# First frequency column of layer 0: normalised and depth-transformed inside the forward stage

## The chip, the cores and the metric

The kernel runs on all 8 NeuronCores of one Trainium2 chip. A core works for itself: it holds the whole input and writes its eighth of the output. The metric is the device time in microseconds (us) of the slowest core. The kernel before takes 856.94 us, the median of three runs (855.61 to 857.45).

## The reference, cut to what matters

Four layers follow one another, each of the form x = x + layer(group-norm(x)). Only layer 0 is touched here:

```python
X = jnp.fft.rfftn(x, s=(127, 127, 127), axes=(0, 1, 2), norm='ortho')   # x: 64 x 64 x 64 x 32, normalised
oc1 = jnp.einsum('dhwi,iodhw->dhwo', X[:m1, :m2, :m3, :], w1s)           # and three more corners, 16 modes each way
...
y = jnp.fft.irfftn(out_ft, s=(fft_d, fft_h, fft_w), axes=(0, 1, 2), norm='ortho')
return y[:d, :h, :w, :]

def _gn(v, G=16, eps=1e-5):
    ...
    return ((g - m) / jnp.sqrt(s + eps)).reshape(v.shape)
```

The transform is linear, so the kernel transforms the raw x over height and width, and normalises afterwards: it takes mean x (transform of a box) from each mode and multiplies by the reciprocal root of the variance.

## The kernel before

Layer 0 has two stages, each a block of its own, and every engine of the core must be through one before any starts the next.

The forward stage (`phase_forward`) reads 32 pairs of images of x, transforms them over height (L470) and width (L481), keeps statistics, and writes the spectra to the tile `modes`. At its end 32 chunks are turned from pair-major to depth-major: TensorE transposes a chunk (`turn_chunk`, four transposes, L510) into a bank of `RING`, seven PSUM banks, and ScalarE (even chunks) and VectorE (odd chunks) put it back into `modes` (`put_back`, L317 and L277). Chunks 2j and 2j+1 make row j, one of 16 frequencies of height. While that runs, VectorE works out variance and mean (L426, L446) and GpSimd takes the root (`pow`, L382), 32 elements a partition.

The depth stage (`phase_depth`) goes over the 16 frequencies of width, kw. Per kw:

- `normalise` (L589 mean times box, twice L596 subtract, L599 multiply) in two halves of eight rows. For kw 0 and 1 VectorE does one half and GpSimd the other; from kw 2 on GpSimd does both. Two tiles `SZ` are cleared once (L729 on VectorE, L654 on GpSimd).
- `transform` (L754): TensorE's transform over depth, in four quads of four rows each, into the PSUM tile `P_d`.
- `operands`: ScalarE (L666) and VectorE (L730 for kw 0, L734 later) copy it to `SZ`, eight copies each.
- `products` (L780): four halves u per kw, each with 2 MB of layer 0's weights from HBM; VectorE multiplies by a mask and adds up (L699, L704), and TensorE transforms back (`back`, L794).

The weights are 64 halves. Halves 0 to 6 are loaded during the forward stage. Half u from 7 on goes to a ring of five buffers, and SyncE's queue issues it (L222) only when an earlier half's products are done: half 7 waits for half 0, half 8 for half 1, half 12 for half 7. `transform(kw + 1)` stands in TensorE's order after the first product half of tile t = 2 kw, so `transform(1)` stands between the products of halves 0 and 1.

Layers 1 to 3 (`phase_images`) follow in a third block.

Of the kernel before, what the change touches and what calls it, by code (L numbers as in the profile page):

```python
# [21 lines left out]
C = 32  # L22
# [139 lines left out]
class ForwardStats:  # L162
# [4 lines left out]
    def __init__(self, pl, l0, psum):  # L167
# [4 lines left out]
        self.spread_var, self.mhalf = pl.sb("spread_var", [128, G]), pl.sb("mhalf", [128, C])  # L172
        self.ve = pl.sb("ve", [128, C])
# [10 lines left out]
class Layer0:  # L184
# [6 lines left out]
    def __init__(self, nc, ctx, once, weights):  # L191
# [41 lines left out]
def phase_forward(nc, x, consts, l0):  # L233
# [5 lines left out]
    with ExitStack() as ctx:  # L239
# [6 lines left out]
        rows = [pl.sb(f"rows{p}", [128, G, 2, KHP * PAIR]) for p in range(2)]  # L246
# [5 lines left out]
        P_z = [[pl.ps(f"pz{p}{part}") for part in range(2)] for p in range(2)]  # L252
# [5 lines left out]
        s_order, s_order_act = pl.sem("order"), pl.sem("order_act")  # L258
        s_t, s_back = pl.sem("t"), {e: pl.sem(f"back_{e}") for e in ("act", "dve")}
# [9 lines left out]
        RING = [*P_h, *P_z[0], *P_z[1]]  # L269
# [99 lines left out]
        def _(pool):  # L369
# [10 lines left out]
            pool.wait_ge(st.s_mh, 1)  # L380
            pool.wait_ge(st.s_ve, 1)
            pool.tensor_tensor(l0.rstd[:], st.ve[:], st.mhalf[:], ALU.pow).then_inc(st.s_root, 1)  # L382

        @block.vector
        def _(dve):
# [43 lines left out]
            for s in range(NP + 1):  # L429
# [8 lines left out]
                if s in VAR_AT:  # L438
# [7 lines left out]
            dve.tensor_scalar(st.ve[:].rearrange("p (a c g) -> p a c g", a=2, c=2), st.spread_var[:].rearrange("p (a g) -> p a g", a=2)  # L446
                              .unsqueeze(2).broadcast_to([128, 2, 2, 8]), 1.0 / (2 * W), EPS, ALU.mult, ALU.add).then_inc(st.s_ve, 1)
            over_pairs(l0.mean, st.own_mean).then_inc(st.s_spread, 1)
            for c in range(5, CHUNKS, 2):
                put_back(dve, "dve", dve.tensor_copy, c)  # L450

        @block.tensor
        def _(pe):
# [63 lines left out]
            for s in range(NP + 1):  # L517
# [12 lines left out]
                if s < NP:  # L530
                    over_h(s, 1)
                    over_h(s, 2)
            pe.wait_ge(s_z, 2 * NP)
            for c in range(CHUNKS):
                turn_chunk(c)
                if c == 1:
                    spreads(3)


def phase_depth(nc, l0, keep, images_dram):  # L540
# [3 lines left out]
    with ExitStack() as ctx:  # L544
# [5 lines left out]
        SZ = [pl.sb(f"sz{p}", [128, 4, 8, 4, 2, 8]) for p in range(2)]  # L550
# [4 lines left out]
        P_d = pl.ps("pd", 2 * 512)  # L555
        P_m = [pl.ps(f"pm{p}", 2 * 512) for p in range(2)]
        P_y = [pl.ps(f"py{p}") for p in range(2)]
        s_zero = [pl.sem(f"zero{p}") for p in range(2)]
        s_f, s_mm, s_cross = pl.sem("f"), pl.sem("mm"), pl.sem("cross")
        s_box, s_centred, s_scaled = [{e: pl.sem(f"{name}_{e}") for e in ("dve", "pool")} for name in ("box", "centred", "scaled")]  # L560
# [6 lines left out]
        banks = P_d[:].rearrange("p (kh rq n m) -> p kh rq n m", kh=8, rq=4, m=8)  # L567
# [18 lines left out]
        def normalise(eng, e, at, kw, half, scratch):  # L586

            rows = by_depth[:, half * 8:half * 8 + 8, :, :, :, kw]
            eng.tensor_tensor(scratch.rearrange("p (j g) r -> p j g r", g=G),  # L589
                              l0.mean[:].unsqueeze(1).unsqueeze(3).broadcast_to([128, 8, G, 2]),  # L590
                              l0.box[:, kw, half * 8:half * 8 + 8].unsqueeze(2).broadcast_to([128, 8, G, 2]),
                              ALU.mult).then_inc(s_box[e], 1)
            eng.wait_ge(s_box[e], at + 1)
# [1481 lines left out]
```

## Time and profile before

| | |
|---|---|
| median of three runs | 856.94 us |
| profiled execution, its own time | 859.96 us |
| its span on the slowest core (core 6) | 858.2 us |
| spans of the eight cores | 845.8 to 858.2 us |
| TensorE busy | 636.4 us (74%) |
| VectorE busy | 539.4 us (63%) |
| ScalarE busy | 280.5 us (33%) |
| GpSimd busy | 279.5 us (33%) |
| HBM read | 183.22 MB |

How to read it: PE is TensorE's matmuls, PEld its weight loads, DVE is VectorE, ACT ScalarE, POOL GpSimd, SPq the queue of SyncE that issues transfers. A row of the timeline gives start in us, length in us, engine, line, operation, output and inputs, shapes, the number of instructions merged, and in brackets the idle time of the engine before it with what ended it. A float32 matmul of the program appears as several instructions. A row of the groups gives the count, then busy us and mean ns of one, then idle us and what ended most of it. A row of the windows gives the stretch and its length, then for PE, PEld, DVE, ACT and POOL the busy us with the count, then the granted clock of TensorE (1.00 is 2.4 GHz, 0.50 is 1.2 GHz), the busy share of the 16 DMA engines, and GB/s.

### The profile page before, as it was taken

The page shows a single profiled execution, that of the slowest core. Times are in us where ns is not written, and L with a number is a line of the kernel's source. Part 1 is how long each engine was busy: PE and PEld are TensorE (multiplying, and loading weights), DVE is VectorE, ACT ScalarE, POOL GpSimd, SP SyncE. Part 2 cuts the span into 40 slices and gives each one's busy share as a digit, 9 for nine tenths or more (in the row PEclk, how much of TensorE's full clock was granted, in tenths as well). Part 3 has the DMA queues.
Part 4 walks back from the last instruction along what each step waited for, and adds up shares of the span by engine and source line. Part 5 has one row for each costly group of instructions (what it writes and reads, how often), then busy time and mean ns, then how long its engine had stood idle before and what let it go on. Part 6 is the DMA issues. An engine that isn't in the chain of part 4 may idle for free. (4 is left out here: it accounts for less than half of the span.)

```text
span 858.2 us, 20966 instructions; the slowest of 8 cores (845.8 to 858.2 us)
## 1 busy us (share of the span) xinstructions
PE 636.4 (74%) x8935; PEld 420.1 (49%) x8935; DVE 539.4 (63%) x1084; ACT 280.5 (33%) x467; POOL 279.5 (33%) x300
## 2 busy tenths in 40 slices
PE   8878788779556676657766655647899989999667
PEld 4666676746424343334434323335245443457566
DVE  2987777888725466566655486415888788744214
ACT  3555454421301110111111011003768666743111
POOL 5898884596999000000000000005322224110000
PEclk9999998879956776786677778757899999999788
DMA  8999998349999999999999999445493335543543
GB/s 262 324 338 338 334 310 299 98 171 324 299 326 340 337 339 340 347 339 331 342 341 344 336 337 338 173 126 169 113 228 101 104 79 144 153 126 91 110 148 150
DMA packets 47000, 211.31 MB, mean 246 GB/s; under 512 B 16488, under 2 KB 27080, under 8 KB 33468
## 3 DMA queue, kind: packets, MB, share of 16 engines
q1 hardware_dynamic: 39462, 199.83, 71.6%
q0 software_dynamic: 2528, 6.25, 2.7%
q10 hardware_dynamic: 4918, 3.89, 1.6%
q8 instruction: 71, 1.16, 0.5%
q14 instruction: 21, 0.17, 0.1%
HBM read 183.22 MB, written 9.44 MB: 225 GB/s over the span
## 5 line engine op out<-in xcount | busy, mean ns | idle before, releaser
L780 PE MATMUL B_pm<-L_w,B_sz 128*32 128x256 f32 x1984 | 169.3, 501 | 123.7 <-DMA L_w<-in_L_conv_w 120.6
L780 PEld LDWEIGHTS B_pm<-L_w,B_sz 128*32 128x32 f32 x1984 | 75.3, 136 | 199.9 <-issue 95.5
L699 DVE TENSOR_TENSOR B_cross<-B_pm,L_diag 128x1024 f32<-128x1024 f32 x63 | 77.2, 1225 | 127.0 <-PE B_pm L780 125.4
L666 ACT ACTIVATE B_sz<-B_pd 32x256 f32<-32x256 f32 x128 | 47.8, 374 | 223.0 <-PE B_pd L754 220.3
L582 POOL DMA_DIRECT2D K_im<-B_y x2 | 1.4, 683 | 281.1 <-ACT B_y L666 281.1
L470 PE MATMUL A_ph<-A_fh,L_once 128*64 128x68 f32 x2048 | 75.2, 230 | 20.7 <-issue 13.3
L470 PEld LDWEIGHTS A_ph<-A_fh,L_once 128*64 128x64 f32 x2048 | 72.7, 142 | 28.6 <-issue 15.2
L704 DVE TENSOR_REDUCE B_r<-B_cross 128x128 f32<-128x1024 f32 x63 | 76.9, 1220 | 2.2
L379 POOL COPY L_once<-L_w 128x768 f32<-128x768 f32 (+2 forms) x60 | 71.6, 1240 | 9.9 <-DMA L_w<-in_x 5.7
L1383 ACT ACTIVATE C_square<-C_wk,K_shut 128x2048 f32<-128x2048 f32 x32 | 63.2, 1995 | 7.5 <-DVE C_wk L1532 6.2
L754 PEld LDWEIGHTS B_pd<-L_fd,L_modes 64*128 64x128 f32 x512 | 57.5, 308 | 16.1 <-issue 16.1
L754 PE MATMUL B_pd<-L_fd,L_modes 64*128 64x128 f32 x512 | 60.6, 399 | 5.4 <-DVE L_modes L599 5.4
L1768 PE MATMUL C_pu<-C_square,K_cb 128*32 128x512 f32 x384 | 53.3, 626 | 12.2 <-DVE C_ub L1545 11.4
L734 DVE COPY B_sz<-B_pd 32x256 f32<-32x256 f32 x120 | 50.8, 423 | 17.7 <-PE B_pd L754 14.4
L317 ACT ACTIVATE A_rows<-A_ph 128x340 f32<-128x340 f32 (+1 forms) x96 | 44.6, 482 | 37.9 <-PE A_ph L470 37.3
L391 DVE BATCH_NORM_STATS2 A_bn<-L_w 128x6 f32<-128x256 f32 x160 | 54.0, 410 | 0.0
L1775 PE MATMUL C_pf<-C_square,K_ca 128*32 128x512 f32 x384 | 52.7, 617 | 0.0
L379 POOL COPY L_once<-L_once 128x768 f32<-128x768 f32 (+2 forms) x36 | 42.9, 1245 | 12.7 <-DMA L_once<-in_x 12.0
L666 ACT ACTIVATE B_y<-B_py 128x128 f32<-128x128 f32 x32 | 8.9, 277 | 114.2 <-PE B_py L794 113.9
L481 PE MATMUL A_pz<-A_rows,A_fw 128*64 128x272 f32 x256 | 40.8, 434 | 4.9 <-issue 3.8
L596 POOL TENSOR_TENSOR L_modes<-L_modes,B_part 128x256 f32<-128x256 f32 x60 | 43.3, 743 | 2.4
L1532 DVE TENSOR_SCALAR C_wk<-C_copies,K_low,K_high 128x2048 f32<-128x2048 f32 x32 | 43.9, 1401 | 0.0
(196 smaller groups left out, 968.1 us busy)
## 6 DMA issues: line engine op xcount, KB each, us to landing
L_w<-in_L_conv_w SPq DMA_DIRECT2D x56, 2048.0 KB, 27.5
L_w<-in_x SPq DMA_DIRECT2D x20, 1024.0 KB, 16.7
L_once<-in_x SPq DMA_DIRECT2D x12, 1024.0 KB, 14.4
L_w<-in_L_conv_w SPq DMA_DIRECT2D x20, 512.0 KB, 15.1
C_copies<-C_xt SPq DMA_DIRECT2D x40, 128.0 KB, 4.1
L_once<-in_L_conv_w SPq DMA_DIRECT2D x8, 512.0 KB, 9.5
C_four<-in_x_own SPq DMA_DIRECT2D x4, 1024.0 KB, 10.2
C_copies<-in_L_conv_W SPq DMA_DIRECT2D x2, 2048.0 KB, 9.2
```

Source lines behind the costliest of these rows:

```text
L379: pool.tensor_copy(XN[n % 2][:, 2 * lo:2 * hi], by_channel[:, 2 * lo:2 * hi]).then_inc(s_order, 1)
L391: ins = dve.bn_stats(st.bn[:, s, pair, :], by_group[:, :, pair])
L470: ins = pe.matmul(P_h[b][c2 * 64:c2 * 64 + 64, (g - lo) * width:(g - lo + 1) * width], XN[n % 2][:, 2 * g + c2], fh[:, :], start=True, sto ...
L666: return act.activation(dst, src, ACT.Copy)
L699: dve.tensor_tensor(cross[:], P_m[half][:, :].rearrange("p (n b) -> p n b", b=8), l0.diag[:].unsqueeze(1).broadcast_to([128, 128, 8]), ALU ...
L704: dve.tensor_reduce(R[t % 2][:, 2 * half:2 * half + 2].rearrange("p k s o -> p (k s o)"), cross[:], AX_X, ALU.add).then_inc(s_r, 1)
L734: operands(dve, lambda d, s: dve.tensor_copy(d, s), 1, t // 2 + 1)
L754: ins = pe.matmul(P_d[:, kg * 128:kg * 128 + 128], by_depth[rows, 4 * quad:4 * quad + 4, :, :, :, kw, ri] .rearrange("p j a c g -> p (j a ...
L780: ins = pe.matmul(P_m[half][kg * 32:kg * 32 + 32, at:at + 256], SZ[kw % 2][:, 2 * half + k2, hh * 4 + kg, 2 * s:2 * s + 2] .rearrange("p r ...
L1383: act.activation(QK[n % 4], WK[n % 3], ACT.Square, bias=shut[:, n % KG:n % KG + 1]).then_inc(s_q, 1)
L1768: ins = pe.matmul(PU[w4 * C:w4 * C + C, :], CB[:, g], QK[n % 4][:, w4 * 512:w4 * 512 + 512], start=(g == 0), stop=(g == KG - 1), tile_posi ...
L1775: ins = pe.matmul(PF[w4 * C:w4 * C + C, :], CA[:, g], QK[n % 4][:, w4 * 512:w4 * 512 + 512], start=(g == 0), stop=(g == KG - 1), tile_posi ...
```

## The change

- Normalising and depth-transforming kw = 0 moves from the start of the depth stage to the end of the forward stage. `normalise_first` works in blocks of rows: GpSimd does rows 0-3, 4-7, 8-11, 12-13 and 14, VectorE does row 15. The mean times box of all 16 rows is made once, in one GpSimd instruction. TensorE does quad 0 after chunk 21, quad 1 after chunk 25, quad 2 after chunk 31, and quad 3 last (`depth_of`). Then it waits for its own last matmul, and the block ends.
- The depth transform's PSUM tile (two banks) now belongs to both stages. `RING` shrinks from seven banks to five.
- The root is taken of 16 elements instead of 32, and a copy on GpSimd spreads it to 32.
- `SZ[0]` lies in the memory of `rows` and is cleared by GpSimd before the root, once the last width transform has read `rows`.
- All of kw = 1 is now normalised by GpSimd, at the start of the depth stage, after it has cleared `SZ[1]`. `transform(1)` and its operand copies move from tile t = 0 to t = 1. From kw = 2 on the places are the old ones.
- VectorE does no normalising in the depth stage.

The diff, cut to its core:

```diff
-        self.spread_var, self.mhalf = pl.sb("spread_var", [128, G]), pl.sb("mhalf", [128, C])
-        self.ve = pl.sb("ve", [128, C])
+        self.spread_var, self.mhalf = pl.sb("spread_var", [128, G]), pl.sb("mhalf", [128, G])
+        self.ve, self.root = pl.sb("ve", [128, G]), pl.sb("root", [128, G])
...
+        self.s_zero = [pl.sem(f"zero{p}") for p in range(2)]
...
+        self.shared = pl.sb("shared", [128, 2 * G * 2 * KHP * PAIR])
+        self.sz0 = self.shared[:, 0:2048].rearrange("p (k n f q m) -> p k n f q m", k=4, n=8, f=4, q=2)
+        self.pd = pl.ps("pd", 2 * 512)
+
+    def over_depth(self, pe, by_depth, kw, quad):
+
+        for ri in range(2):
+            for sign in range(2):
+                rows, kg = slice(sign * 64, sign * 64 + 64), sign * 4 + quad
+                ins = pe.matmul(self.pd[:, kg * 128:kg * 128 + 128],
+                                by_depth[rows, 4 * quad:4 * quad + 4, :, :, :, kw, ri]
+                                .rearrange("p j a c g -> p (j a c g)"), self.fd[rows, ri],
+                                start=(ri == 0), stop=(ri == 1), tile_position=(sign * 64, 0))
+        return ins
...
-        rows = [pl.sb(f"rows{p}", [128, G, 2, KHP * PAIR]) for p in range(2)]
+        rows = [half.rearrange("p (g r f) -> p g r f", g=G, r=2)
+                for half in (l0.shared[:, 0:G * 2 * KHP * PAIR], l0.shared[:, G * 2 * KHP * PAIR:])]
...
-        P_z = [[pl.ps(f"pz{p}{part}") for part in range(2)] for p in range(2)]
+        P_z = [[pl.ps(f"pz0{part}")[:, :] for part in range(2)], [l0.pd[:, part * 512:part * 512 + 512] for part in range(2)]]
...
-        RING = [*P_h, *P_z[0], *P_z[1]]
+        RING = [*[bank[:, :] for bank in P_h], *P_z[0]]
+        DEPTH_AFTER = {21: 0, 25: 1, 31: 2}
+        first = st.bn[:].rearrange("p n a s -> p (n a s)")[:, 0:2 * M * G].rearrange("p (j g r) -> p j g r", j=M, r=2)
...
+                 RING[c % len(RING)].rearrange("p (g n q) -> p n g q", g=4, n=4)).then_inc(s_back[e], 1)
+
+        def normalise_first(eng, e, at, js):
+
+            for back in s_back.values():
+                eng.wait_ge(back, js.stop)
+            rows_of = by_depth[:, js, :, :, :, 0]
+            for c2 in range(2):
+                ours = rows_of[:, :, :, c2].rearrange("p j a g r -> p (j a) g r")
+                eng.tensor_tensor(ours, ours, first[:, js].rearrange("p j (a g) r -> p (j a) g r", a=2),
+                                  ALU.subtract).then_inc(s_less[e], 1)
+            eng.wait_ge(s_less[e], 2 * at + 2)
+            each = rows_of.rearrange("p j a c g r -> p j (a c g) r")
+            eng.tensor_tensor(each, each, l0.rstd[:].unsqueeze(1).unsqueeze(3).broadcast_to([128, js.stop - js.start, C, 2]),
+                              ALU.mult).then_inc(s_done[e], 1)
...
             pool.wait_ge(st.s_mh, 1)
+            pool.wait_ge(s_w, NP)
+            pool.memset(l0.sz0, 0.0).then_inc(l0.s_zero[0], 1)
             pool.wait_ge(st.s_ve, 1)
-            pool.tensor_tensor(l0.rstd[:], st.ve[:], st.mhalf[:], ALU.pow).then_inc(st.s_root, 1)
+            pool.tensor_tensor(st.root[:], st.ve[:], st.mhalf[:], ALU.pow).then_inc(st.s_root, 1)
+            pool.wait_ge(st.s_root, 1)
+            pool.tensor_copy(l0.rstd[:].rearrange("p (a c g) -> p a c g", a=2, c=2),
+                             st.root[:].rearrange("p (a g) -> p a g", a=2).unsqueeze(2).broadcast_to([128, 2, 2, 8])
+                             ).then_inc(s_wide, 1)
+            pool.wait_ge(st.s_pvar, NP // st.BATCH)
+            pool.wait_ge(l0.tables_in, 16 * 4)
+            pool.wait_ge(st.s_spread, 2)
+            pool.tensor_tensor(first, l0.mean[:].unsqueeze(1).unsqueeze(3).broadcast_to([128, M, G, 2]),
+                               l0.box[:, 0].unsqueeze(2).broadcast_to([128, M, G, 2]), ALU.mult).then_inc(s_box, 1)
+            pool.wait_ge(s_wide, 1)
+            pool.wait_ge(s_box, 1)
+            for at, js in enumerate((slice(0, 4), slice(4, 8), slice(8, 12), slice(12, 14), slice(14, 15))):
+                normalise_first(pool, "pool", at, js)
...
-            dve.tensor_scalar(st.ve[:].rearrange("p (a c g) -> p a c g", a=2, c=2), st.spread_var[:].rearrange("p (a g) -> p a g", a=2)
-                              .unsqueeze(2).broadcast_to([128, 2, 2, 8]), 1.0 / (2 * W), EPS, ALU.mult, ALU.add).then_inc(st.s_ve, 1)
+            dve.tensor_scalar(st.ve[:], st.spread_var[:], 1.0 / (2 * W), EPS, ALU.mult, ALU.add).then_inc(st.s_ve, 1)
...
+            dve.wait_ge(s_wide, 1)
+            dve.wait_ge(s_box, 1)
+            normalise_first(dve, "dve", 0, slice(15, 16))
...
+            def depth_of(quad):
+
+                pe.wait_ge(s_done["pool"], min(quad + 1, 3) + 2 * (quad // 3))
+                if quad == 3:
+                    pe.wait_ge(s_done["dve"], 1)
+                return l0.over_depth(pe, by_depth, 0, quad)
+
             pe.wait_ge(s_z, 2 * NP)
+            pe.wait_ge(l0.tables_in, 16 * 4)
             for c in range(CHUNKS):
                 turn_chunk(c)
                 if c == 1:
                     spreads(3)
+                if c in DEPTH_AFTER:
+                    depth_of(DEPTH_AFTER[c])
+            depth_of(3).then_inc(s_d, 1)
+            pe.wait_ge(s_d, 1)
...
-        SZ = [pl.sb(f"sz{p}", [128, 4, 8, 4, 2, 8]) for p in range(2)]
+        SZ = [l0.sz0, pl.sb("sz1", [128, 4, 8, 4, 2, 8])[:]]
...
+        NEXT_AT = {1: 1} | {2 * kw - 2: kw for kw in range(2, KW)}
...
-        def normalise(eng, e, at, kw, half, scratch):
...
+        def normalise(pool, kw, half):
...
+        def operands(eng, copy, share, kw):
+
+            if kw >= 1:
+                eng.wait_ge(s_f, kw)
             if kw < 2:
-                eng.wait_ge(s_scaled[("dve", "pool")[half]], kw + 1)
-            else:
-                eng.wait_ge(s_scaled["pool"], 2 * kw - 2 + half + 1)
-
...
-            pool.wait_ge(l0.tables_in, 16 * 4)
-            for kw in range(2):
-                normalise(pool, "pool", kw, kw, 1, part[:])
-                if kw == 0:
-                    pool.memset(SZ[1][:], 0.0).then_inc(s_zero[1], 1)
-            for kw in range(2, KW):
+            pool.memset(SZ[1], 0.0).then_inc(l0.s_zero[1], 1)
+            for kw in range(1, KW):
                 for half in range(2):
-                    normalise(pool, "pool", 2 * kw - 2 + half, kw, half, part[:])
+                    normalise(pool, kw, half)
...
-                if t % 2 == 0 and t // 2 + 1 < KW:
-                    operands(act, copy, 0, t // 2 + 1)
+                if t in NEXT_AT:
+                    operands(act, copy, 0, NEXT_AT[t])
...
-            dve.wait_ge(l0.tables_in, 16 * 4)
-            scratch = cross[:].rearrange("p n b -> p (n b)")[:, 0:256].rearrange("p (n r) -> p n r", r=2)
-            for kw in range(2):
-                normalise(dve, "dve", kw, kw, 0, scratch)
-                if kw == 0:
-                    dve.memset(SZ[0][:], 0.0).then_inc(s_zero[0], 1)
...
-                if kw >= 1:
-                    for e in range(2):
-                        pe.wait_ge(s_keep[e], 8 * kw)
+                for e in range(2):
+                    pe.wait_ge(s_keep[e], 8 * kw)
                 for quad in range(M // 4):
                     if quad % 2 == 0:
-                        normalised(pe, kw, quad // 2)
-                    for ri in range(2):
-                        for sign in range(2):
-                            rows, kg = slice(sign * 64, sign * 64 + 64), sign * 4 + quad
-                            ins = pe.matmul(P_d[:, kg * 128:kg * 128 + 128],
-                                            by_depth[rows, 4 * quad:4 * quad + 4, :, :, :, kw, ri]
-                                            .rearrange("p j a c g -> p (j a c g)"), l0.fd[rows, ri],
-                                            start=(ri == 0), stop=(ri == 1), tile_position=(sign * 64, 0))
+                        pe.wait_ge(s_scaled, 2 * (kw - 1) + quad // 2 + 1)
+                    ins = l0.over_depth(pe, by_depth, kw, quad)
                 ins.then_inc(s_f, 1)
...
-            pe.wait_ge(l0.tables_in, 16 * 4)
-            transform(0)
             for t in range(TILES):
                 products(t, 0)
-                if t % 2 == 0 and t // 2 + 1 < KW:
-                    transform(t // 2 + 1)
+                if t in NEXT_AT:
+                    transform(NEXT_AT[t])
```

## Rows read from the trace of the kernel before

**Rows 1.** Costliest groups of the page: the products of the depth stage

```profile
L780 PE MATMUL B_pm<-L_w,B_sz 128*32 128x256 f32 x1984 | 169.3, 501 | 123.7 <-DMA L_w<-in_L_conv_w 120.6
```

**Rows 2.** Windows of core 6 around the hand-over, and 100 us of the depth stage

```profile
160.00:170.00 10.00, 4.59 (x42) 4.38 (x42) 8.29 (x10) 3.59 (x6) 4.45 (x5) 0.92 0.00 0
170.00:180.00 10.00, 6.88 (x64) 4.94 (x64) 8.19 (x13) 2.99 (x8) 9.61 (x11) 0.50 0.00 0
180.00:190.00 10.00, 7.72 (x100) 5.57 (x96) 7.98 (x12) 3.00 (x8) 9.53 (x13) 0.90 0.70 257
...
300.00:400.00 100.00, 65.46 (x686) 39.01 (x680) 64.23 (x112) 14.17 (x40) 0.00 (x0) 0.75 1.00 341
```

**Rows 3.** Line 222, the ring's weight loads, on cores 0, 3 and 6

```profile
L222 SPq DMA_DIRECT2D L_w<-in_L_conv_w x56: 327/328/737, 174.9 to 514.0; - x56
...
L222 SPq DMA_DIRECT2D L_w<-in_L_conv_w x56: 327/328/579, 178.1 to 518.3; - x56
...
L222 SPq DMA_DIRECT2D L_w<-in_L_conv_w x56: 327/328/1073, 180.5 to 521.5; - x56
```

**Rows 4.** Timeline of core 6, TensorE, from the last transposes into the depth stage

```profile
155.40 0.86 PEld L510 LDWEIGHTS A_pz<-A_ident,L_modes 128*128 128x128 f32 x8 [0.22 <-DVE L_modes L277]
...
163.76 0.60 PE L510 MATMUL A_pz<-A_ident,L_modes 128*128 128x128 f32 x4
169.77 3.89 PE L754 MATMUL B_pd<-L_fd,L_modes 64*128 64x128 f32 x32 [5.41 <-DVE L_modes L599]
176.78 3.64 PE L780 MATMUL B_pm<-L_w,B_sz 128*32 128x256 f32 x32 [3.12 <-ACT B_sz L666]
...
184.06 3.66 PE L780 MATMUL B_pm<-L_w,B_sz 128*32 128x256 f32 x64
190.34 0.71 PE L794 MATMUL B_py<-B_r,L_ed 128*128 128x128 f32 x4 [2.62 <-DVE B_r L704]
190.99 3.66 PE L780 MATMUL B_pm<-L_w,B_sz 128*32 128x256 f32 x64
...
204.58 0.71 PE L794 MATMUL B_py<-B_r,L_ed 128*128 128x128 f32 x4 [1.99 <-DVE B_r L704]
205.22 5.35 PE L780 MATMUL B_pm<-L_w,B_sz 128*32 128x256 f32 x64
```

**Rows 5.** Timeline of core 6, VectorE, over the hand-over

```profile
153.63 0.18 DVE L446 TENSOR_SCALAR A_ve<-A_spread_var 128x32 f32<-128x32 f32 x1
...
155.26 1.28 DVE L277 COPY L_modes<-A_ph 128x512 f32<-128x512 f32 x2
...
164.40 0.69 DVE L277 COPY L_modes<-A_pz 128x512 f32<-128x512 f32 x1 [0.18 <-PE A_pz L510]
...
170.00 1.76 DVE L729 MEMSET B_sz<- 128x2048 f32 x1 [0.38 <-issue]
...
174.91 3.60 DVE L730 COPY B_sz<-B_pd 32x256 f32<-32x256 f32 x8
```

**Rows 6.** Timeline of core 6, GpSimd, over the hand-over

```profile
153.96 5.45 POOL L382 TENSOR_TENSOR L_rstd<-A_ve,A_mhalf 128x32 f32<-128x32 f32 x1 [15.76 <-DVE A_ve L446]
...
170.78 1.73 POOL L589 TENSOR_TENSOR B_part<-L_mean,L_box 128x256 f32<-128x256 f32 x1
```

**Rows 7.** Groups of GpSimd, by shape, from 175 to 280 us

```profile
L596 POOL TENSOR_TENSOR L_modes<-L_modes,B_part 128x256 f32<-128x256 f32 x56 | 39.9, 734 | 2.2
L599 POOL TENSOR_TENSOR L_modes<-L_modes,L_rstd 128x512 f32<-128x512 f32 x29 | 34.3, 1183 | 2.3
L589 POOL TENSOR_TENSOR B_part<-L_mean,L_box 128x256 f32<-128x256 f32 x28 | 17.3, 618 | 0.0
```

**Rows 8.** Groups of GpSimd, by shape, whole span: the root of two elements

```profile
L1305 POOL TENSOR_TENSOR C_rs_ch<-C_ve_ch,C_mhalf 128x2 f32<-128x2 f32 x4 | 7.3, 1828 | 65.2 <-DVE C_ve_ch L1491 65.2
```

**Rows 9.** Spans and mean granted clock of cores 3 and 6

```profile
core 3: 845.8 us, clock 0.871
...
core 6: 858.2 us, clock 0.837
```

More of the change, by code:

```diff
@@ L258, in phase_forward @@
         s_order, s_order_act = pl.sem("order"), pl.sem("order_act")
+        s_wide, s_box, s_d = pl.sem("wide"), pl.sem("box"), pl.sem("d")
+        s_less, s_done = [{e: pl.sem(f"{name}_{e}") for e in ("dve", "pool")} for name in ("less", "done")]
         s_t, s_back = pl.sem("t"), {e: pl.sem(f"back_{e}") for e in ("act", "dve")}
@@ L554, in phase_depth @@
         Y = [(pl, Places(nc, ctx, "B", side="right"))[p].sb(f"y{p}", [128, 2, 4, 4, C]) for p in range(2)]
-        P_d = pl.ps("pd", 2 * 512)
         P_m = [pl.ps(f"pm{p}", 2 * 512) for p in range(2)]
         P_y = [pl.ps(f"py{p}") for p in range(2)]
-        s_zero = [pl.sem(f"zero{p}") for p in range(2)]
         s_f, s_mm, s_cross = pl.sem("f"), pl.sem("mm"), pl.sem("cross")
-        s_box, s_centred, s_scaled = [{e: pl.sem(f"{name}_{e}") for e in ("dve", "pool")} for name in ("box", "centred", "scaled")]
+        s_box, s_centred, s_scaled = pl.sem("box"), pl.sem("centred"), pl.sem("scaled")
         s_r, s_b, s_y = pl.sem("r"), pl.sem("b"), pl.sem("y")
@@ L566, in phase_depth @@
         by_depth = l0.by_depth()
-        banks = P_d[:].rearrange("p (kh rq n m) -> p kh rq n m", kh=8, rq=4, m=8)
+        NEXT_AT = {1: 1} | {2 * kw - 2: kw for kw in range(2, KW)}
+        banks = l0.pd[:].rearrange("p (kh rq n m) -> p kh rq n m", kh=8, rq=4, m=8)
         dst = images_dram.rearrange("g d r e (w f) -> w g (d r) e f", w=KW // 4)
@@ L584, in first_rows @@
                               ).then_inc(sem, 16)
-        def normalise(eng, e, at, kw, half, scratch):
+        def normalise(pool, kw, half):
+            at, scratch = 2 * (kw - 1) + half, part[:]
             rows = by_depth[:, half * 8:half * 8 + 8, :, :, :, kw]
[L589 to L593, printed above, removed]
+            pool.tensor_tensor(scratch.rearrange("p (j g) r -> p j g r", g=G),
+                               l0.mean[:].unsqueeze(1).unsqueeze(3).broadcast_to([128, 8, G, 2]),
+                               l0.box[:, kw, half * 8:half * 8 + 8].unsqueeze(2).broadcast_to([128, 8, G, 2]),
+                               ALU.mult).then_inc(s_box, 1)
+            pool.wait_ge(s_box, at + 1)
@@ L601, in normalised @@
-        def normalised(eng, kw, half):
+            pool.tensor_tensor(each, each, l0.rstd[:].unsqueeze(1).unsqueeze(3).broadcast_to([128, 8, C, 2]), ALU.mult).then_inc(s_scaled, 1)
+        def operands(eng, copy, share, kw):
+            if kw >= 1:
+                eng.wait_ge(s_f, kw)
             if kw < 2:
-                eng.wait_ge(s_scaled[("dve", "pool")[half]], kw + 1)
-            else:
-                eng.wait_ge(s_scaled["pool"], 2 * kw - 2 + half + 1)
-        def operands(eng, copy, share, kw):
-            eng.wait_ge(s_f, kw + 1)
-            if kw < 2:
-                eng.wait_ge(s_zero[kw], 1)
+                eng.wait_ge(l0.s_zero[kw], 1)
```

10 lines of the change are left out of this document (4 added, 6 removed).

## The prediction

> **What bounds the kernel now.** I read the costliest groups first. The products of the depth stage waited 120.6 us for weights [rows 1], far more than for anything else, so transfers bound that stage. The windows say where this begins: 300 to 400 us has the 16 DMA engines busy at 1.00 and 341 GB/s, while 160 to 180 us has them at 0.00 [rows 2]. The seven halves loaded ahead have landed by then, and the ring may only be refilled when the first products are done.
>
> So the question is when the stream of the ring's 56 whole loads starts, and whether its length depends on the start. It hardly does: from the first issue to the last it is 339.1 us on core 0 (514.0 - 174.9), 340.2 on core 3 and 341.0 on core 6 [rows 3]. Core 0 starts 5.6 us before core 6 and issues its last load 7.5 us before it. A load every 341.0 / 55 = 6.2 us is the pace, and the start is the only part that this change can move.
>
> The timeline of core 6 then gives the path to the start [rows 4, 5]. The last transposes end at 164.36 (163.76 + 0.60), VectorE's last copy at 165.09. Normalising, depth transform, operand copies and the first products follow one another: 169.77 the transform, 174.91 VectorE's copies, 176.78 the products of half 0, which end at 180.42, and the first load is issued at 180.47. From the last copy to the first load that is 15.4 us, with the DMA engines idle.
>
> **The change part by part**, on core 6.
>
> The ring of banks. With seven banks chunk 12 waited for the copy of chunk 5: TensorE resumed at 155.40, as VectorE finished it [rows 4]. VectorE is late there because it has just made mean and variance, and then catches up, two copies in 1.28 us [rows 5]. With five banks chunk 10 waits for that same copy, so the rest runs two chunks later. Chunks 12 to 31 took from 155.40 to 164.36, 0.45 each; two are +0.9. After that five banks do: a copy takes 0.69 us and starts 0.04 us after its pair is turned [rows 5], which is less than the 0.9 us that the next pair takes, and three more banks wait behind it. If that cover were gone the price would be some 0.1 us a pair; I take none.
>
> The interposed quads. The transform of kw = 0 took 3.89 us, 0.97 a quad, at 1.2 GHz, and it hardly shortens at the upper clock. Two quads stand before the last transposes: +1.9. So these end at 164.36 + 0.9 + 1.9 = 167.2. The third quad runs to 168.1, under the last copies and the last normalising, and is hidden.
>
> GpSimd's chain must keep ahead of the quads. Clearing `SZ[0]` (some 1.8 us, by VectorE's 1.76 [rows 5]) falls before 153.96, when GpSimd sat idle for 15.76 us [rows 6]: it costs nothing. Then:
> - The root of 32 elements took 5.45 us, of 2 elements 1.83 [rows 6, 8]. For 16 the line between them gives 1.83 + 14 x 0.121 = 3.5. Bounds: 2.7 (in proportion to the elements) and 5.45 (no gain). I take 3.5: done at 157.5.
> - The spreading copy of 32 elements: 0.2, an estimate from VectorE's 0.18 for as many [rows 5].
> - Mean times box, 512 elements in one: between 2 x 0.62 and the 1.18 of the multiply of that size [rows 7]; 1.2. Done at 158.9.
> - A block of four rows has half the elements of the old half: two subtracts and a multiply, half of 2 x 0.73 + 1.18 [rows 7], so 1.3, and 0.15 between them: 1.45. The upper bound is the undivided price, 2.65. I take 1.45, since 0.62 for 256 and 1.18 for 512 elements are nearly in proportion. Blocks end at 160.4 and 161.9; the third must wait for row 11 and ends near 164.8.
>
> Chunks 10 to 21 end at 155.4 + 12 x 0.45 = 160.8, and quad 0 needs the block of 160.4: met by 0.4 us. Quad 1 comes at 163.5 against 161.9, quad 2 at 167.2 against 164.8. No stall, but the first is tight.
>
> The tail. The last pair's copies end at 167.9. VectorE then normalises row 15 in three operations of 32 to 64 elements, each near the 0.18 us of [rows 5]: 0.6 with the waits. GpSimd's blocks of rows 12-13 and 14 (0.9 and 0.8 by the same proportions, with a floor of some 0.15 an instruction) start at 166.2 and end about 168.0. Quad 3 runs 168.5 to 169.5. Between the old stages 0.3 us passed (165.09 to VectorE's next start at 165.41). So the depth stage begins at 169.8, where the old transform of kw = 0 ended at 173.66.
>
> The operand copies. In the old order VectorE's four first copies began at 174.91, behind its normalising of kw = 1, and the products at 176.78: 1.85 us, though ScalarE was free from 173.7. Now nothing stands ahead of them: products at 169.8 + 1.85 = 171.7. This is a second gain, 174.91 - 173.66 = 1.25 us.
>
> The products of half 0. They took 3.64 us for 32 instructions at a granted clock of 0.50 (170 to 180 us, [rows 2]), against 3.66 for 64 at 184.06 [rows 4]. So they take 1.8 to 3.6. Before them TensorE was idle for 5.4 and 3.1 us with 3.9 of work between; now it is idle for 0.4 and 2.2 us. Gaps like the second go both ways: after 2.62 us the 64 instructions took 3.66, after 1.99 they took 5.35, partly at 1.2 GHz [rows 4]. I take 3.2. First load: 171.7 + 3.2 + 0.05 = 174.9, against 180.47: 5.5 us earlier, with 5.1 and 6.9 for the two levels.
>
> The moved `transform(1)`. GpSimd clears `SZ[1]` (1.8 us) and normalises kw = 1 alone, two halves of 0.62 + 2 x 0.73 + 1.18 + 0.1 = 3.4 us [rows 7]: from 169.8 to 178.4. TensorE gets there after three products, near 178 to 179. Queued behind it are `back(0)` and the products of halves 3 and 4, and behind those ScalarE's and VectorE's copies. SyncE needs half 3's products before the loads of halves 7, 8 and 9 have run out, 3 x 6.2 us after 174.9: 193. Half 3 comes near 186. So it is free, and some 7 us of delay would still be. The products of half 7, which free the first buffer again, were done about 207 to 209; VectorE has one normalising less and TensorE one transform less in that stage, so they move by at least as much as the stream. No transfer is added or moved on any queue; SyncE's own order is as it was.
>
> One rule speaks against putting this work beside the transposes. GpSimd's mean times box at 170.78 took 1.73 us instead of 0.62 and ended 0.75 after VectorE's clearing did (171.76) [rows 5 to 7]. The Trainium skill (SBUF — State Buffer, section "SBUF: two separate sides") says that VectorE and GpSimd share a port pair as an exclusive lock; a VectorE operation with two inputs in SBUF, or in a two-port mode, shuts GpSimd out for its whole length. By that rule the copies out of PSUM (one input) should leave GpSimd alone. If they did lock, each of a block's three instructions could wait for a copy of 0.69, and a block would cost 1.45 + 2.1 = 3.55; what that gives is in the second rival.
>
> **The sum.** 180.47 - 174.9 = 5.5 us off the start of the stream, so off its end and the end of the kernel. Against the profiled execution's own 859.96 us (its span 858.2 and 1.8 around it) that gives 854.4; it ran 3.0 over the median. Against the median: 856.94 - 5.5 = 851.4.
>
> **The rivals.**
> - *TensorE stays at 2.4 GHz over the hand-over, chance 0.20.* Half 0's products take 1.8: gain 6.9, 850.0. For it: the transposes and quads now run nearly without a gap. Against it: the 1.99 us gap above.
> - *GpSimd is the bound, chance 0.16.* The root takes 5.45 and blocks cost 2.65: blocks end at 163.5, 166.1 and 168.8, and the two small ones near 171.3. Quad 3 ends 2.9 us later: gain 2.6, 854.3. Blocks of 3.55 behind a root of 3.5 end at 158.9 + 3 x 3.55 = 169.5, and the two small ones, when no copy is left to wait for, at 171.2: the same time (0.04 of the 0.16). For it: only 0.4 us of slack at quad 0, and the 1.73 us of [rows 6]. Against it: the proportion of the prices.
> - *The gain is lost in the refill or the load of half 0 waits for something else, chance 0.10.* The hand-over shrinks, but the first five issues don't come fast enough, or the eight cores, all earlier, read no faster together. It needs over 7 us of delay in `transform(1)`, or a stream longer than the 339 to 341 us that the cores show [rows 3]. Time 856.3.
> - *Slower, by the third block, chance 0.06.* From the last load of the 56 to the end of its span core 3 needs 327.5 us and core 6 336.7 [rows 3, 9], at clocks of 0.871 and 0.837 for the span. The slowest core sets the time, and where the load on TensorE's clock falls among cores may change. This decides from 5.5 + 1.7 = 7.2 us on top of core 6's 336.7; a spread of 9.2 us exists, but core 6 is already at its upper end. Time 859.
> - The forecast itself: 0.48.
>
> **How the numbers follow.** The likeliest is 851.4. About 0.2% (1.7 us) is what a measurement of this kernel can tell from no change. Faster by more: the forecast, the first and the second rival hold 0.84, less 0.02 for a GpSimd chain later than both its bounds: 0.82. Within: 0.11, the third rival and a little of the second. Slower: 0.07, the last rival and a little of the third. The range goes down to 849.2, the rival at 2.4 GHz and 0.8 for the draw of the medians, and up to 855.2, GpSimd's 854.3 and 0.9 for the same; beyond it lie the last two rivals, 0.16, and some 0.04 below.
>
> **What would show each step.** The first issue of L222 on the slowest core some 5.5 us nearer to the last over-width transform, and the stretch with DMA at 0.00 shorter by as much. The transposes ending 2.8 us later, with no idle time of TensorE ahead of quad 0 put down to GpSimd. The root near 3.5 us. Products of half 0 within 2 us of the stage's start. The length from first to last L222 at 339 to 341. The forecast is wrong if GpSimd releases the quads, if waits for weights grow by what the hand-over saves, or if the third block differs by more than 2 us on the slowest core.

## The result, and the profile after

The changed kernel took 853.13 us, the median of twelve runs, against 858.63 for the kernel before on the same chip. The ratio is 0.9937, 95% interval 0.9912 to 0.9961: 5.4 us faster, between 3.3 and 7.6. Two repeats gave 0.9945 (0.9924 to 0.9966) and 0.9943 (0.9916 to 0.9969), so about 5 us. Some executions of either kernel are a few per cent longer, with a lower clock on the cores of one or both dies; ratios and eight-core means leave these out, medians don't.

A second measure is used below beside the slowest core: the **eight-core mean**, the spans of all eight cores averaged over the executions of a timing. It repeats better: 843.8, 843.3 and 843.4 us in the three timings of the changed kernel, and 849.1, 850.0 and 849.4 in three of the kernel before. Beside the kernel before, the two repeats are 5.7 us shorter by it (95% interval 1.1 either way) and 6.0 (1.4 either way).

The profiled execution took 852.73 us, and its slowest core is core 1, span 850.9. TensorE's timeline there, from the last transposes on, answers to [rows 4]:

```profile
149.43 1.09 PE L561 MATMUL A_ph<-A_ident,L_modes 128*128 128x128 f32 x8 [1.36 <-DVE L_modes L450]
...
155.43 1.53 PE L561 MATMUL A_ph<-A_ident,L_modes 128*128 128x128 f32 x12 [0.85 <-DVE L_modes L297]
...
160.82 1.15 PE L219 MATMUL L_pd<-L_fd,L_modes 64*128 64x128 f32 x8
...
163.79 1.15 PE L219 MATMUL L_pd<-L_fd,L_modes 64*128 64x128 f32 x8
...
166.68 1.04 PE L561 MATMUL A_ph<-A_ident,L_modes 128*128 128x128 f32 x8
...
167.64 1.15 PE L219 MATMUL L_pd<-L_fd,L_modes 64*128 64x128 f32 x8
...
169.33 1.15 PE L219 MATMUL L_pd<-L_fd,L_modes 64*128 64x128 f32 x8 [0.54 <-DVE L_modes L311]
...
172.91 7.28 PE L820 MATMUL B_pm<-L_w,L_shared 128*32 128x256 f32 x80 [2.43 <-DVE L_shared L777]
```

The new wait at 155.43 is the five banks'. The first three quads start without a wait. Quad 3 waits 0.54 us for VectorE's last normalising, the products 2.43 for the operand copies.

VectorE's and then GpSimd's rows of the same core's timeline answer to [rows 5, 6]:

```profile
167.75 0.69 DVE L297 COPY L_modes<-A_ph 128x512 f32<-128x512 f32 x1 [0.18 <-PE A_ph L561]
168.58 0.35 DVE L307 TENSOR_TENSOR L_modes<-L_modes,A_bn 128x32 f32<-128x32 f32 x2
168.96 0.23 DVE L311 TENSOR_TENSOR L_modes<-L_modes,L_rstd 128x64 f32<-128x64 f32 x1
171.05 3.60 DVE L777 COPY L_shared<-L_pd 32x256 f32<-32x256 f32 x8 [1.86 <-PEq L254]
...
153.92 2.93 POOL L418 TENSOR_TENSOR A_root<-A_ve,A_mhalf 128x16 f32<-128x16 f32 x1 [3.91 <-DVE A_ve L495]
156.91 0.21 POOL L420 COPY L_rstd<-A_root 128x32 f32<-128x32 f32 x1
157.08 1.06 POOL L426 TENSOR_TENSOR A_bn<-L_mean,L_box 128x512 f32<-128x512 f32 x1
158.27 0.89 POOL L307 TENSOR_TENSOR L_modes<-L_modes,A_bn 128x128 f32<-128x128 f32 x2
159.23 0.68 POOL L311 TENSOR_TENSOR L_modes<-L_modes,L_rstd 128x256 f32<-128x256 f32 x1
```

GpSimd's first block is ready at 159.91, 0.91 us before quad 0 starts. The windows of core 1 answer to [rows 2]:

```profile
160.00:170.00 10.00, 9.46 (x79) 8.55 (x78) 5.42 (x10) 4.19 (x7) 4.86 (x12) 1.00 0.01 2
170.00:180.00 10.00, 7.57 (x86) 4.30 (x88) 6.43 (x11) 2.99 (x8) 8.68 (x10) 0.66 0.14 49
180.00:190.00 10.00, 10.00 (x130) 7.57 (x122) 9.18 (x14) 3.27 (x9) 9.53 (x13) 1.00 0.99 302
300.00:400.00 100.00, 64.65 (x672) 38.60 (x672) 64.86 (x112) 14.17 (x40) 0.00 (x0) 0.78 1.00 340
```

The pace of the stream is as before (1.00, 340 GB/s), and between 180 and 190 us the DMA engines are busy at 0.99 where they were at 0.70 on core 6 before.

Cores reach the hand-over at different times (first transpose from 145.9 to 152.9 us here), so absolute starts compare badly. What compares is the **start distance**: from the first transpose to the issue of the ring's first load. It repeats within 0.1 us where TensorE's clock is the same. On core 0 of the kernel before, and on core 1 after, TensorE's first transposes and SyncE's first ring load:

```profile
143.85 1.09 PE L510 MATMUL A_ph<-A_ident,L_modes 128*128 128x128 f32 x8 [1.36 <-DVE L_modes L401]
...
174.93 16.25 SPq L222 DMA_DIRECT2D L_w<-in_L_conv_w  x5
```

```profile
176.61 28.29 SPq L237 DMA_DIRECT2D L_w<-in_L_conv_w  x6
```

That is 174.93 - 143.85 = 31.08, and 176.61 - 149.43 = 27.18. On cores whose first eight transpose instructions took 1.09 us (the comparable cores of what follows) it was 30.71 to 31.10 us before (six cores, median 31.0) and 26.47 to 27.22 after (six cores, median 27.17). So the load starts 3.9 us earlier, not 5.5. Over all eight cores the mean is 31.4 before and 27.4 after, the same difference nearly.

### The profile page after: what moved, and what is told of

Read it like the earlier page. It is cut to its first block and busy times, and to the rows that moved or that the text cites. A ratio compares the mean times of both kernels' runs of the same rounds, so it can differ in the third digit from the quotient of the medians.

```text
span 850.9 us, 20987 instructions; the slowest of 8 cores (836.7 to 850.9 us)
## 1 busy us (share of the span) xinstructions
PE 635.6 (75%) x8935; PEld 418.0 (49%) x8935; DVE 531.8 (62%) x1078; ACT 280.6 (33%) x467; POOL 286.2 (34%) x318
## 3 DMA queue, kind: packets, MB, share of 16 engines
q10 hardware_dynamic: 4918, 3.89, 1.5%
## 5 line engine op out<-in xcount | busy, mean ns | idle before, releaser
L820 PE MATMUL B_pm<-L_w,B_sz 128*32 128x256 f32 x960 | 85.5, 516 | 67.5 <-DMA L_w<-in_L_conv_w 67.5
L820 PE MATMUL B_pm<-L_w,L_shared 128*32 128x256 f32 x1024 | 85.1, 492 | 55.0 <-DMA L_w<-in_L_conv_w 52.6
L820 PEld LDWEIGHTS B_pm<-L_w,B_sz 128*32 128x32 f32 x960 | 37.2, 139 | 106.3 <-issue 53.9
L820 PEld LDWEIGHTS B_pm<-L_w,L_shared 128*32 128x32 f32 x1024 | 39.0, 135 | 93.0 <-issue 44.2
L219 PEld LDWEIGHTS L_pd<-L_fd,L_modes 64*128 64x128 f32 x512 | 57.7, 308 | 11.3 <-issue 10.6
L719 ACT ACTIVATE B_sz<-L_pd 32x256 f32<-32x256 f32 x64 | 23.9, 374 | 119.0 <-PE L_pd L219 117.6
L219 PE MATMUL L_pd<-L_fd,L_modes 64*128 64x128 f32 x512 | 61.3, 395 | 0.5 <-DVE L_modes L311 0.5
L351 ACT ACTIVATE L_shared<-A_ph 128x340 f32<-128x340 f32 (+1 forms) x96 | 44.8, 483 | 41.1 <-PE A_ph L521 40.5
L719 ACT ACTIVATE L_shared<-L_pd 32x256 f32<-32x256 f32 x64 | 23.9, 374 | 95.8 <-PE L_pd L219 91.7
```

What stands on the lines that cost most here:

```text
L219: ins = pe.matmul(self.pd[:, kg * 128:kg * 128 + 128], by_depth[rows, 4 * quad:4 * quad + 4, :, :, :, kw, ri] .rearrange("p j a c g -> p ( ...
L719: return act.activation(dst, src, ACT.Copy)
L820: ins = pe.matmul(P_m[half][kg * 32:kg * 32 + 32, at:at + 256], SZ[kw % 2][:, 2 * half + k2, hh * 4 + kg, 2 * s:2 * s + 2] .rearrange("p r ...
```

## The experiments

**The changed kernel again, twice.**

> The changed kernel once more, timed beside the kernel before. I measure the start distance: from the first transpose (its start) to the issue of the ring's first load, on cores whose first eight transpose instructions took 1.09 us; it is 31.0 us before and 27.2 after. Theory 1 (start): the end moves one for one with the first load, so the ratio is 1 - 3.9/857 = 0.9955. Theory 2 (stage): something behind the start was gained as well, VectorE's freed time or the moved transform shortening the stream, and the ratio stays at 0.9935 or below.

> The changed kernel again, beside the two: its ratio to the kernel before has been 0.9937 and 0.9945. Theory 1 alone (start distance 3.9 us less) wants 0.9955; with the refill's 0.1 MB more in the first 62 us of the stream (0.3 us), 0.9951.

Measured: 0.9945 and 0.9943, start distances of 26.9 and 27.2 in the median. These ratios lie between the two theories, and their intervals hold both 0.9955 and 0.9935. The eight-core mean decides it: 5.7 us less within 1.1 and 6.0 within 1.4, where the start alone gives 3.9. So some 2 us more than the start distance were gained, and theory 1 is not the whole of it. They weren't gained ahead of the first transpose, which starts at 147.2 us in the mean of the cores before and at 148.1, 147.8 and 149.5 in the three profiles after. The mean over the eight cores of the stretch from the first to the last ring load is 339.7 us before and 337.7, 337.7 and 337.1 after, but 338.0 in the kernel before with five banks, and it varies from 331.4 to 343.0 among the cores after. So where those 2 us lie is not shown.

**Is the end moved one for one with the start?** A delay on GpSimd ahead of quad 3:

```diff
             for at, js in enumerate((slice(0, 4), slice(4, 8), slice(8, 12), slice(12, 14), slice(14, 15))):
                 normalise_first(pool, "pool", at, js)
+            for n in range(18):
+                pool.memset(warm[:], 1.0).then_inc(s_late, 1)
+                pool.wait_ge(s_late, n + 1)
...
                 if quad == 3:
                     pe.wait_ge(s_done["dve"], 1)
+                    pe.wait_ge(s_late, 18)
```

> The changed kernel with 18 small clears on GpSimd ahead of quad 3, some 0.57 us each with their waits, 10.3 in all. Start distance 27.2 + about 10 = 37. Theory 1: the time is the changed kernel's plus what the start distance has grown by, 10 us, ratio about 1.007 against before. Theory 2, or a stage that isn't bound from its start: part of the delay is absorbed, plus 5 us or less, ratio 1.001 or below.

Measured: the ratio against before is 1.0032 (1.0007 to 1.0058), 7.5 us over the 0.9945 of the changed kernel beside it, with some 3 us of uncertainty. The 1.007 of theory 1 lies above that interval, and the 1.001 of theory 2 just inside it. TensorE's timeline and the issue of the first load on core 0:

```profile
180.65 1.24 PE L219 MATMUL L_pd<-L_fd,L_modes 64*128 64x128 f32 x8 [10.48 <-POOL A_warm L434]
...
188.00 3.12 SPq L237 DMA_DIRECT2D L_w<-in_L_conv_w  x2
```

The start distance is 37.20, that is 10.0 more. The spans of this execution and of the first repeat, here of two cores each (e_delay first):

```profile
core 0: 855.1 us, clock 0.861
...
core 5: 860.8 us, clock 0.851
```

```profile
core 0: 843.8 us, clock 0.875
...
core 5: 848.9 us, clock 0.865
```

Single executions differ by more than is at stake, so the eight-core mean is the better witness: 852.1 against 843.3 us for the changed kernel beside it, 8.7 more, within 1.1. The start distance grew by 10.0 on the comparable cores and by 10.3 in the mean of all eight. So theory 2's 5 us or less is out, and the start carries most of a delay to the end, but not quite one for one: of ten microseconds, some one and a half are absorbed.

**The second frequency alone**, in the kernel before:

```diff
-            for kw in range(2):
-                normalise(dve, "dve", kw, kw, 0, scratch)
-                if kw == 0:
-                    dve.memset(SZ[0][:], 0.0).then_inc(s_zero[0], 1)
+            normalise(dve, "dve", 0, 0, 0, scratch)
+            dve.memset(SZ[0][:], 0.0).then_inc(s_zero[0], 1)
...
-                if t % 2 == 0 and t // 2 + 1 < KW:
-                    transform(t // 2 + 1)
+                if t in NEXT_AT:
+                    transform(NEXT_AT[t])
```

with `NEXT_AT` as in the changed kernel, and GpSimd normalising all of kw = 1.

> The kernel before with only the second frequency later: GpSimd normalises all of kw 1, its transform and operand copies stand at t = 1. Everything for kw 0 is in its old place. VectorE's operand copies can start 1.25 us earlier. Theory 1: start distance 31.0 - 1.2 = 29.8, time 1.2 us shorter, ratio 0.9986. Theory 2: the freed VectorE and the earlier products of halves 1 and 2 are worth more, ratio 0.997 or below.

Measured: 0.9956 (0.9931 to 0.9980), 3.8 us, and a start distance of 28.1 on four of the six comparable cores, 28.7 and 29.9 on the others. Theory 1's 0.9986 is outside the interval and theory 2's 0.997 or below is met, but not only for theory 2's reason: the start itself moved 2.9 us instead of 1.2. TensorE on cores 0 and 2 shows why:

```profile
166.58 3.81 PE L751 MATMUL B_pd<-L_fd,L_modes 64*128 64x128 f32 x32 [5.42 <-DVE L_modes L600]
172.30 5.50 PE L777 MATMUL B_pm<-L_w,B_sz 128*32 128x256 f32 x96 [1.91 <-ACT B_sz L665]
```

```profile
167.34 3.89 PE L751 MATMUL B_pd<-L_fd,L_modes 64*128 64x128 f32 x32 [5.42 <-DVE L_modes L600]
173.13 8.25 PE L777 MATMUL B_pm<-L_w,B_sz 128*32 128x256 f32 x96 [1.91 <-ACT B_sz L665]
```

The wait ahead of the products is 1.91 us instead of 3.1, and on core 0 three halves take 5.50 us: they run at 2.4 GHz, where the kernel before, and core 2 here, ran half 0 at 1.2. The 1.3 us by which the products start earlier (26.1 us after the first transpose, not 27.4) brought another 1.7 of clock with them. So of the start distance this small part alone has 2.9 of the 3.9 us, and the whole first part, the transforms among the transposes, adds 1.0 to it. The eight-core mean is 3.9 us under the kernel before, within 1.4.

**The first frequency alone**: the changed kernel with `NEXT_AT = {0: 1} | ...`.

> The changed kernel with the second frequency's transform and copies at t = 0 again, between the products of halves 0 and 1, where they wait for GpSimd. Start distance unchanged, 27.2, but halves 1 to 4 are done some 5 us later. Theory 1: the ring's loads still follow each other without a gap, the time is that of the changed kernel within 0.2%. Theory 2 (the refill behind the first load matters): the loads of halves 8 to 11 come too late, DMA's share falls below 0.9 between the first and the fifth load, and the time grows by 2 us or more.

Measured: 0.9960 (0.9930 to 0.9989) and a start distance of 27.17. That is 1.5 us more than the changed kernel's mean of 0.9942, with 3 us of uncertainty, so the ratio doesn't decide. The eight-core mean does: it is 2.5 us under the kernel before, within 1.2, where the changed kernel with the same start is 5.8 under, within 0.8 for both repeats together. So the place of the second frequency's transform is worth 3.3 us, within 1.4. The windows show a part of it. Core 0 of the changed kernel, whose first load was issued at 173.03, then of this one, with its first load at 178.29; so each pair of rows covers about 2 to 12 us behind the load:

```profile
175.00:180.00 5.00, 5.00 (x70) 3.75 (x64) 4.38 (x5) 0.00 (x0) 4.76 (x7) 0.97 0.96 411
180.00:185.00 5.00, 5.00 (x78) 3.56 (x80) 4.41 (x9) 3.27 (x9) 4.76 (x7) 1.00 1.03 374
```

```profile
180.00:185.00 5.00, 3.89 (x40) 2.77 (x40) 2.30 (x5) 1.52 (x5) 4.77 (x7) 0.84 0.89 375
185.00:190.00 5.00, 4.06 (x56) 2.19 (x48) 4.71 (x8) 1.47 (x4) 4.73 (x7) 0.82 0.25 59
```

The second load doesn't come before the first has run out: the DMA engines fall to a share of 0.25. By the GB/s of the windows, added up from 2 to 62 us behind the first load and averaged over the cores, 18.5 MB moved here and 19.3, 19.1 and 19.0 MB in the three profiles of the changed kernel. At 0.34 MB a microsecond the missing 0.6 MB are 1.8 us. That is theory 2: the refill behind the first load matters, and the changed kernel has it without a gap because the second frequency's transform stands behind three products. The kernel before moved 19.1 MB in the same stretch, so this gap doesn't explain the 2 us by which the changed kernel beats its own start distance.

**Five banks alone**, in the kernel before: `RING = [*P_h, *P_z[0]]`.

> The kernel before with five banks in the ring of transposes instead of seven. My step: chunk 10 waits where chunk 12 did, the transposes end 0.9 us later, start distance 31.9. If, where the first transposes ran at 2.4 GHz, TensorE hadn't waited at all before, the wait is a new one and the loss 1.0 to 1.5. If five banks are enough, 31.0.

```profile
145.77 1.09 PE L510 MATMUL A_ph<-A_ident,L_modes 128*128 128x128 f32 x8 [1.36 <-DVE L_modes L401]
...
151.78 1.53 PE L510 MATMUL A_ph<-A_ident,L_modes 128*128 128x128 f32 x12 [0.86 <-DVE L_modes L277]
```

The second row, on core 1, is the new wait, at the place and nearly of the length of the changed kernel's (0.85). From the first transpose to the last's end it is 15.83 us instead of 14.96: 0.87. The start distance came to 31.10 to 31.95 (31.4 in the median, where I expected 31.9), with the products of half 0 between 2.81 and 3.64 us; products begin at 28.27 instead of 27.39 after the first transpose, 0.88 later.

**How much room has GpSimd's chain?** The changed kernel with the root of 32 elements.

> The changed kernel with the root of all 32 elements again: 5.45 us instead of the 2.93 measured. It shows the slack of GpSimd's chain at quad 0: the first block was done 0.9 us before quad 0 started. If that is the slack, quad 0 waits 1.6 us and the start distance is 28.8. If later blocks have room, part of it comes back: 28.

```profile
151.09 5.46 POOL L418 TENSOR_TENSOR A_root<-A_ve,A_mhalf 128x32 f32<-128x32 f32 x1 [3.93 <-DVE A_ve L493]
...
159.64 1.15 PE L219 MATMUL L_pd<-L_fd,L_modes 64*128 64x128 f32 x8 [1.59 <-POOL L_modes L311]
```

As expected: quad 0 now waits 1.59 us for GpSimd, and the start distance is 28.83 on two cores where nothing else was late, 1.66 more. On the three others it is 29.6 to 30.1: there the clock fell after that wait, and eight transpose instructions took 1.91 us instead of 1.04 (core 2):

```profile
158.05 1.15 PE L219 MATMUL L_pd<-L_fd,L_modes 64*128 64x128 f32 x8 [1.58 <-POOL L_modes L311]
...
159.62 1.91 PE L560 MATMUL A_pz<-A_ident,L_modes 128*128 128x128 f32 x8
```

Of this run, of e_ring5 and of e_quads only the hand-over is read, not the time. The room at quad 0 was 0.9 us; beyond it the chain is paid in full, and sometimes the clock on top.

**Is it the wait that halves the clock?** Work for TensorE while it waits:

```diff
+            for n in range(4):
+                pe.matmul(P_y[1][:, 256:512], l0.fd[:, 0], l0.fd[:].rearrange("p r m -> p (r m)"), start=True, stop=True)
             for t in range(TILES):
                 products(t, 0)
```

> The changed kernel with four matmuls of a table by itself, into an unused part of a PSUM bank, at the start of the depth stage, where TensorE waits 2.4 us for the first operand copies. If half 0's products run at 1.2 GHz because of that wait: their 32 instructions take 1.8 instead of 3.6 us, start distance 27.2 - 1.8 = 25.4, ratio against before 1.8 us under the changed kernel's. If the clock falls all the same (the wait ahead of quad 3 is enough for it), or the four outlast the wait: 27.2 or more.

```profile
172.02 1.96 PE L838 MATMUL B_py<-L_fd 128*128 128x256 f32 x8 [0.56 <-PEq L254]
173.92 5.47 PE L820 MATMUL B_pm<-L_w,L_shared 128*32 128x256 f32 x96
```

```profile
170.54 3.60 PE L838 MATMUL B_py<-L_fd 128*128 128x256 f32 x8 [0.56 <-PEq L254]
174.07 5.39 PE L820 MATMUL B_pm<-L_w,L_shared 128*32 128x256 f32 x96
```

On core 0 (first fence) the clock stayed up: the products start where they did and half 0's are 1.7 us shorter, start distance 25.5 on three of seven comparable cores. On core 2, and three more, the clock had already fallen when the matmuls came: they took up to 3.60 us instead of 1.96, outlasted the wait, and what the products gained was lost to them: 27.14. Both expected cases occur. The ratio, 0.9929 (0.9901 to 0.9956), can't be told from the changed kernel's, and neither can the eight-core mean, 843.0 us.

**Must the quads stand among the transposes?** `DEPTH_AFTER = {31: (0, 1, 2)}` in the changed kernel.

> The changed kernel with quads 0, 1 and 2 all after the last transpose instead of two among them. The two interposed quads cost the transposes 18.28 - 14.96 - 0.87 (five banks) = 2.45 us. If the wait for the last normalising (0.55 us) and quad 2 hold room for them: transposes end at 15.8, quads until 19, quad 3 until 20.1 where it ended at 21.05, start distance 26.2. If they don't: the two quads come on top behind the transposes and it stays at 27.2.

```profile
164.97 1.04 PE L561 MATMUL A_ph<-A_ident,L_modes 128*128 128x128 f32 x8
165.94 3.79 PE L219 MATMUL L_pd<-L_fd,L_modes 64*128 64x128 f32 x32
172.17 7.07 PE L821 MATMUL B_pm<-L_w,L_shared 128*32 128x256 f32 x96 [2.44 <-DVE L_shared L778]
```

All four quads run in one piece right behind the transposes, in 3.79 us, and quad 3 finds row 15 ready. The products begin 21.98 us after the first transpose instead of 23.48. That is 1.5 us better, where 1.0 was expected: quads placed apart cost 1.2 each, in one piece 0.95. Start distances are 23.97 to 25.67, by the clock of half 0's products.

**Both together, and the first load in two parts.** Three matmuls for the wait, quads late; then also half 7's load split, the first part released by half of half 0's products:

```diff
+                if u == l0.FIRST:
+                    sp.wait_ge(s_k, 1)
+                    sp.dma_start(l0.weights_of(u)[:, 0:2048], l0.weights[u][:, 0:2048]).then_inc(l0.w_in[0], 16)
                 sp.wait_ge(s_mm, before + 1)
+                if u == l0.FIRST:
+                    sp.dma_start(l0.weights_of(u)[:, 2048:4096], l0.weights[u][:, 2048:4096]).then_inc(l0.w_in[0], 16)
...
+                    if (u, k2) == (0, 1):
+                        ins.then_inc(s_k, 1)
```

> The changed kernel with quads 0, 1 and 2 after the last transpose, and three table matmuls at the start of the depth stage while TensorE waits. With the quads late there was no idle time left ahead of quad 3, so if the clock falls for lack of work in the two waits together, it now stays at 2.4 GHz on every core: products of half 0 at +21.98, 1.83 us long, start distance 23.9 against 27.2, ratio 3.3 us under the changed kernel's, near 0.990. If the clock falls on some cores as with the four alone: 25.7 there.

> The one before, and the load of half 7 in two parts, the first as soon as the first half of the products of half 0 is done. Start distance 0.9 us less, 23.0; the second part follows 0.9 us later and keeps the DMA engines busy. If the start is all that counts, 0.9 us shorter than the one before, which is less than the timing tells; if a 1 MB transfer of 128 rows of 8 KB moves more slowly, nothing.

```profile
165.99 3.79 PE L219 MATMUL L_pd<-L_fd,L_modes 64*128 64x128 f32 x32
170.35 1.53 PE L839 MATMUL B_py<-L_fd 128*128 128x256 f32 x6 [0.58 <-PEq L254]
172.22 5.50 PE L821 MATMUL B_pm<-L_w,L_shared 128*32 128x256 f32 x96 [0.33 <-ACT L_shared L720]
```

Measured for e_two: on all eight cores three halves took 5.50 us, so the clock was up everywhere; start distance 23.95 to 23.98, 3.2 less than the changed kernel's. Ratio 0.9928 (0.9903 to 0.9953), so less was gained than the 0.990 that I expected. For e_best: 23.10 on the comparable cores, ratio 0.9915 (0.9883 to 0.9947), median 850.18 us against 858.28 before and 852.39 for the changed kernel beside it. It is clearly faster than the kernel before. The start distances are 3.2 and 4.1 us under the changed kernel's; the ratios, 1.2 and 2.3 us lower than its mean, have intervals that overlap with it. By the eight-core mean e_best is 2.4 us under the changed kernel beside it, within 1.6, so it is faster; e_two is 1.5 under, within 1.7, which is not clear of zero. Both values are smaller than the start distances promise, though the intervals nearly reach them.

## Why the prediction was right, and where not

The time (851.4 forecast against 856.94, that is 5.5 us less), the direction and the main of the mechanism held: the kernel is bound by a stream of weights whose start the hand-over sets, and e_delay shows that most of a delay of that start, 8.7 of some 10 us, reaches the end. But the sum of 5.5 us was for the start, and the start moved 3.9. That the time came out near 5.5 all the same was luck: terms mis-sized by 1.7 us met some 2 us of gain behind the start, which the forecast had at nothing. By the steps, on like cores:

- *Five banks, +0.9.* Right: 0.87 in e_ring5, by the wait that was named.
- *Two quads among the transposes, +1.9.* They cost 2.45 (18.28 - 14.96 - 0.87). I priced a quad as a quarter of the 3.89 us of an unbroken run; among transposes each costs 1.2. This is the first term mis-sized, by 0.5.
- *The tail.* From the last transpose's end to quad 3 I had 1.3, it took 1.6. From quad 3's start to the first operand copy I had 1.3 (0.97 and 0.3), it took 1.7 (171.05 - 169.33): the quad's last matmul is waited for, and from its end at 170.48 the crossing takes 0.57 instead of 0.3. Together 0.7.
- *Operand copies to products, 1.85.* Right: 172.91 - 171.05 = 1.86, and the gain of 1.25 us behind VectorE's old normalising is real; e_second_later starts its products at +26.1 instead of +27.4.
- *Half 0's products, 3.2.* From their start to the load it took 3.7 on six of the eight cores, at a clock of 0.50, and 2.8 and 3.0 on the other two. Mis-sized by 0.5. The rival at 2.4 GHz wasn't met anywhere in full; it needed the waits filled (e_two).
- These are 0.5 + 0.7 + 0.5 = 1.7: 5.5 - 1.7 = 3.8, against 3.9.
- *GpSimd keeps ahead.* Right, with 0.9 us of room instead of 0.4: the root of 16 took 2.93 (3.5 forecast, on a straight line from 2 elements to 32 that the measured three don't follow), the box 1.06 (1.2), a block 1.64 (1.45). e_root32 shows that the rival's price would have been paid at full once the room was gone.
- *Free `transform(1)`, 7 us of room.* It cost nothing in the place that it has, but the room was overrated, and the place itself is worth 3.3 us (within 1.4) against the old one at the same start. With the transform back at t = 0, some 5 us later for halves 1 to 4, the DMA engines ran dry (e_in_place). My argument looked at half 3 alone and not at half 1, which must be done before the first load has run out.
- *The start is the only part that this change can move.* Not so: the eight-core mean fell by 5.8 us, the start distance by 3.9.
- *The lock on the port pair.* While VectorE copied out of PSUM, GpSimd's two subtracts took 0.89 us (158.27, a copy at 158.31) and 0.92 (163.87, a copy at 163.90), its multiply 0.68 to 0.71, about half of the old prices of [rows 7] (0.45 a subtract where half is 0.37, 0.69 where half is 0.59). Copies with a PSUM input didn't shut GpSimd out. By the Trainium skill (SBUF — State Buffer, section "SBUF: two separate sides") they should leave it alone, and the trace agrees.

The rivals: the refill's and the third block's loss didn't occur.

What stays open is where the 2 us between the start distance (3.9) and the eight-core mean (5.8) come from. The kernels that keep `transform(1)` at t = 0 don't show such a surplus (e_in_place: a start distance 3.9 us shorter, 2.5 us gained), so its new place is the likeliest source; no run separates it in the kernel before from the start, since e_second_later moved both.

## What to carry to other kernels

Where a stage is bound by a stream that can't start before some piece of compute is done, look for the chain up to the first release, and count the idle time ahead of each TensorE step in it: here waits of 0.54 and 2.43 us were followed by products at the lower clock, which cost 1.7 us more, and with the waits gone or filled (e_two) that came back. Measure such a change twice: by a distance inside the trace, from an event that both kernels share, and by the mean over all cores and executions, which here tells apart kernels some 1.5 us from each other in 850. The slowest core's time tells less, and the distance alone misses what happens behind it. And before moving work among other work, ask whether it fits in one piece into the wait at the end: here that was 1.5 us better.

## What the runs showed of the hardware

- GpSimd's power took 1.83 us for 2 elements a partition [rows 8], 2.93 for 16 and 5.46 for 32. The three don't lie on a line: 1.10 us for the 14 elements after the second, 2.53 for the next 16.
- TensorE's clock at the hand-over: with waits of 0.54 and 2.43 us the products of half 0 ran at 1.2 GHz on most cores (granted clock 0.50 from 172.91 to 178.40 on core 1 of the changed kernel), with one wait of 1.91 behind 3.8 us of transform at 2.4 on four of six like cores, and with waits of 0.58 and 0.33 at 2.4 on all eight.
